# The first turn of a product-key memory: moving the second turn's ranking, one table split and the filler matmuls

**Profiler page.** How to read it: one execution, slowest core, us unless ns; L and a number is a source line. 1 busy time by engine, 2 the same in 40 slices (tenths; PEclk the granted TensorE clock), 3 DMA queues, 4 the chain that set the end, 5 groups by cost and what they waited for, 6 DMA issues and landing times. The chain is left out here.

```text
span 814.1 us, 14488 instructions; the slowest of 8 cores (810.3 to 814.1 us)
## 1 busy us (share of the span) xinstructions
PE 768.9 (94%) x4200; PEld 537.7 (66%) x4200; DVE 704.5 (87%) x2018; ACT 663.0 (81%) x1348; POOL 600.1 (74%) x697
## 2 busy tenths in 40 slices
PE   7977789999999999999999999999999999998886
PEld 6937456767676767676767676767676767676565
DVE  7796679999999999999999999999999997756546
ACT  7623789999898999998989999989899999975541
POOL 1631698888888888888888888888888888863410
PEclk7799699999999999999999999999999999999989
DMA  9200000020002000200020002000200000000000
GB/s 231 89 1 1 1 1 0 1 105 1 2 1 104 2 1 2 104 2 1 2 104 1 1 1 104 1 1 2 104 1 1 1 1 2 1 0 2 1 1 14
DMA packets 4520, 20.23 MB, mean 25 GB/s; under 512 B 2207, under 2 KB 2790, under 8 KB 3386
## 3 DMA queue, kind: packets, MB, share of 16 engines
q1 hardware_dynamic: 4442, 19.30, 6.9%
HBM read 19.04 MB, written 0.26 MB: 24 GB/s over the span
## 5 line engine op out<-in xcount | busy, mean ns | idle before, releaser
L982 POOL TENSOR_TENSOR k_wlow<-k_w,k_whigh 128x512 fp32r<-128x512 f32 x384 | 493.9, 1309 | 83.5 <-ACT k_whigh L1259 83.4
L1448 DVE SCALAR_TENSOR_TENSOR k_w<-bank,k_ew 128x512 f32<-128x512 f32 x512 | 345.1, 679 | 23.5 <-PE bank L1068 14.0
L1255 ACT ACTIVATE k_ew<-bank 128x512 f32<-128x512 f32 x512 | 298.4, 596 | 9.9 <-PE bank L1037 7.4
L1259 ACT ACTIVATE k_whigh<-k_w 128x512 fp32r<-128x512 f32 x384 | 242.3, 631 | 41.2 <-DVE k_w L1448 38.5
L1060 PE MATMUL bank<-k_whigh,k_thigh 128*128 128x512 f32 x384 | 216.2, 563 | 4.0 <-ACT k_kvs L1271 3.6
L1037 PE MATMUL bank<-k_pieces,k_sel 128*128 128x512 f16 x512 | 198.8, 390 | 8.5 <-DVE k_w L1448 7.4
L1068 PE MATMUL bank<-k_wlow,k_thigh 128*128 128x512 f32 x384 | 154.9, 403 | 0.3 <-POOL k_wlow L982 0.3
L1065 PE MATMUL bank<-k_whigh,k_tlow 128*128 128x512 f32 x384 | 154.1, 401 | 0.0
L1063 PE MATMUL bank<-k_w,k_table 128*128 128x512 f32 x256 | 133.3, 602 | 0.0
L1037 PEld LDWEIGHTS bank<-k_pieces,k_sel 128*128 128x128 f16 x512 | 54.1, 106 | 92.6 <-issue 46.6
L1060 PEld LDWEIGHTS bank<-k_whigh,k_thigh 128*128 128x128 f32 x384 | 74.9, 195 | 26.9 <-issue 16.9
(11 more groups left out here) (303 smaller groups left out, 1127.1 us busy)
## 6 DMA issues: line engine op xcount, KB each, us to landing
k_table<-in_table SPq DMA_DIRECT2D x8, 2048.0 KB, 8.6
k_sel<-in_pair_sel SPq DMA_DIRECT2D x1, 512.0 KB
wtab<-in_w_tables SPq DMA_DIRECT2D x1, 288.0 KB, 3.1
bxcx<-in_ssm_bc SPq DMA_DIRECT2D x1, 256.0 KB, 3.0
wk<-in_wq_pk_keys SPq DMA_DIRECT2D x1, 256.0 KB, 5.0
out<-h SPq DMA_DIRECT2D x2, 128.0 KB, 2.0
e_w<-in_w SPq DMA_DIRECT2D x1, 130.0 KB
wq<-in_wq SPq DMA_DIRECT2D x1, 128.0 KB
```

The lines of the kernel that those rows point to most:

```text
L982: G.tensor_tensor(wlow[:, r, :], wt[:, r, :], whigh[:, r, :].bitcast(F32), ALU.subtract).then_inc(s["wlow"], 1)
L1255: A.activation(ew[:, g % 4, :], Z[g % 4][:], ACT.Exp).then_inc(s["exp"], 1)
L1259: A.activation(whigh[:, g % RING, :], wt[:, g % RING, :], ACT.Copy).then_inc(s["whigh"], 1)
L1448: V.scalar_tensor_tensor(wt[:, g % RING, :], Z[g % 4][:], -SHIFT, ew[:, g % 4, :], ALU.is_ge, ALU.mult).then_inc(s["weight"], 1)
```

**Timings so far.**

- time, median of 3 executions: 819.2 us (817.64 to 829.43)
- profiled execution: its own time, span of the slowest core (core 5): 815.91 us, 814.1 us
- spans of the eight cores: 810.3 to 814.1 us
- mean granted TensorE clock of the cores: 0.968 to 0.984
- busy over the whole span, core 5: PE 94%, DVE 87%, ACT 81%, POOL 74%
- one rest of a tile on POOL (L982): 1309 ns, 24 in a turn
- one selection of a tile on DVE (L1448): 679 ns, 32 in a turn

**Task.**

```python
h = tokens_layer(...)                              # (16, 512, 64)
h = h + state_space_layer(layernorm(h))
h = h + memory_layer(layernorm(h))                 # the layer that the diff touches
h = h + window_attention(layernorm(h))
h = h + mixture_of_experts(layernorm(h))

def memory_layer(x):                               # 8 heads, 64 keys per half, 4096 values per head
    q = (x @ Wq).reshape(b, n, HEADS, DIM) * DIM ** (-0.5)
    # product keys: two halves of 64 scores, the 16 best of each,
    # the 16 best of their 256 sums, softmax over these
    sim = einsum('pbnhd,pkhd->pbnhk', (x @ Wq_pk) split in two halves, pk_keys)
    scores, idx = top_k(sim, 16)
    score = scores[0][..., :, None] + scores[1][..., None, :]
    final_scores, pk_idx = top_k(score, 16)
    w = softmax(final_scores)
    k = einsum('bnhk,bnhkd->bnhd', w, keys_table[ind])
    v = einsum('bnhk,bnhkd->bnhd', w, values_table[ind])
    return causal_softmax_attention(q, k, v) @ Wo
```

**Modification.** Only the beginning of the layer and turn 0 are changed; turns 1 to 15 keep their order.

- PE: the score matmuls of turn 1 move from ahead of the loop to tile 1 of turn 0. The 37 fillers behind the scores of turn 0 are no longer in one run: 10, then 9, 7, 5, 4 and 2, each group behind a wait for a step of the ranking of turn 0. Four more stand behind the first transposes.
- ACT: the copy of turn 1's scores moves to tile 2.
- DVE: the steps of turn 1's ranking up to tile 17 stand two tiles later, the later ones stay. Three memsets move from the stage's begin to behind the ranking of turn 0.
- POOL: the rest of the second half of the first table is formed at the stage's begin. In turn 0 the candidates stand at tile 11 (were at 9) and the bound at 18 (was at 19).

```diff
--- before.py
+++ after.py
@@ -981,17 +981,17 @@
                 r = g % RING
                 G.tensor_tensor(wlow[:, r, :], wt[:, r, :], whigh[:, r, :].bitcast(F32), ALU.subtract).then_inc(s["wlow"], 1)
 
+            raw, high, low = half_table(t, 1)
+            G.tensor_tensor(low, raw, high.bitcast(F32), ALU.subtract).then_inc(s["firstlow"], 1)
             combine(0)
             offsets(0)
             inverse_pieces(0)
-            raw, high, low = half_table(t, 1)
-            G.tensor_tensor(low, raw, high.bitcast(F32), ALU.subtract).then_inc(s["firstlow"], 1)
             for n in range(N):
                 for jp in range(JT):
                     if n + 1 < N:
-                        if jp == 9:
+                        if jp == (9 if n else 11):
                             combine(n + 1)
-                        if jp == 19:
+                        if jp == (19 if n else 18):
                             offsets(n + 1)
                         if jp == 27:
                             inverse_pieces(n + 1)
@@ -1157,14 +1157,23 @@
             pe.wait_ge(s["xlow"], 1)
             for i in range(2 * TT):
                 scores(0, i)
-            warm_up(nc, k, 37)
+            warm_up(nc, k, 10)
+            pe.wait_ge(s["ranked"], 1)
+            warm_up(nc, k, 9)
+            pe.wait_ge(s["cands"], 1)
+            warm_up(nc, k, 7)
+            pe.wait_ge(s["finals"], 1)
+            warm_up(nc, k, 5)
+            pe.wait_ge(s["offsets"], 1)
+            warm_up(nc, k, 4)
+            pe.wait_ge(s["hi"], 1)
+            warm_up(nc, k, 2)
             pe.wait_ge(s["xlow"], B)
             turn_pieces(0, 0)
+            warm_up(nc, k, 4)
             for jp in range(AHEAD):
                 pair_scores(jp)
             turn_pieces(0, 1)
-            for i in range(2 * TT):
-                scores(1, i)
             for n in range(N):
                 m, ahead = n - 1, n + 1 < N
                 for jp in range(JT):
@@ -1185,6 +1194,9 @@
                     if jp in (24, 26) and ahead:
                         turn_pieces(n + 1, (jp - 24) // 2)
 
+                    if g == 1:
+                        for i in range(2 * TT):
+                            scores(1, i)
                     for i in range(4):
                         if SCORES_AT <= jp < SCORES_AT + 2 and n + 2 < N:
                             scores(n + 2, 4 * (jp - SCORES_AT) + i)
@@ -1306,11 +1318,12 @@
             for g in range(AHEAD - 1):
                 exps(g)
             copy_pieces(0, 1)
-            copy_scores(1)
             for n in range(N):
                 m, ahead = n - 1, n + 1 < N
                 for jp in range(JT):
                     g = n * JT + jp
+                    if g == 2:
+                        copy_scores(1)
                     if jp == 31 and n + 2 < N:
                         copy_scores(n + 2)
                     if m >= 0:
@@ -1491,9 +1504,6 @@
                      16: [(select_next, 0), (select_next, 1)], 17: [(select_next, 2), (select_next, 3)],
                      21: [(bounded, 0)], 23: [(low, 0), (low, 1)], 24: [(sum_tops, 0)], 25: [(inverse, 0)]}
             ch.link(V.memset(shift[:], 0.0))
-            for half in range(2):
-                ch.add(V.memset(ks[half * D:(half + 1) * D, 1 - half, :], 0.0))
-            ch.link(V.memset(zp[:, :, 3:, :], 0.0))
             for b in range(B):
                 at = slice(b * S, (b + 1) * S)
                 e.wait_ge(s["xhigh"], b + 1)
@@ -1501,7 +1511,11 @@
             for at in sorted(STEPS):
                 for step, i in STEPS[at]:
                     step(0, i)
+            for half in range(2):
+                ch.add(V.memset(ks[half * D:(half + 1) * D, 1 - half, :], 0.0))
+            ch.add(V.memset(zp[:, :, 3:, :], 0.0))
             weights(0)
+            ch.wait()
             for n in range(N):
                 m, ahead = n - 1, n + 1 < N
                 for jp in range(JT):
@@ -1516,7 +1530,7 @@
                             if jp == at["add"]:
                                 att_add(m, it)
                     if ahead:
-                        for step, i in STEPS.get(jp, ()):
+                        for step, i in STEPS.get(jp if n or jp > 19 else jp - 2, ()):
                             step(n + 1, i)
                     if n // B + 1 < H:
                         for i, (high_at, low_at) in enumerate(PART_AT):
```

**Estimate beforehand.** Small DVE and ACT steps bound the begin; DVE, then POOL, the loop. Overlapping gains of 2.5 us at the begin and 1.5 at the bound sum to 4 us: 815.0 us expected, 811.5 to 818.5.

**Effect.** The edit saved 0.55% of the run time.

The changed kernel takes 813.66 us (median of 7 executions, 812.41 to 816.68) against 818.95 us before (median of 7): a ratio of 0.9945, with a 95% interval of 0.9924 to 0.9966. Its profiled execution took 813.17 us. The ratios, the mean spans and the times of the experiments leave out slow executions, in which the cores of one die have a lower granted clock than the others and the time is some per cent longer.

The account below looks back on a forecast made before the run.

Parts of the forecast that it names:

- 2.5 us at the layer's begin: Layer's begin: DVE's earlier start, idle time filled with selections, POOL's earlier start and the clock, overlapping, sum to 2.5 us.
- 1.5 us at the bound of turn 1: Bound of turn 1: one tile earlier on POOL, most of DVE's 1.92 us and PE's 1.42 us waits go.
- the share of the clock: Layer's begin: spread fillers keep the clock nearer 1.00 than 0.50, worth about 1 us in transposes and scores.
- the 3 us that the forecast left for them: Begin and bound: what the moved instructions bring of the 4 us gain, beside about 1 us for the clock.
- one rest less ahead of the bound: POOL's queue in turn 0: the bound stands one tile earlier, removing most of DVE's 1.92 us wait.
- The memsets: Layer's begin on DVE: memsets hold DVE up, so moving them starts the chain about 0.45 us earlier.
- The idle times that the prediction read: Turn 0: DVE idles 4.10 us until turn 1's scores are copied; POOL waits 3.94 us for its first high part.
- Up to 2.8 us earlier: POOL's start on its first rest in turn 0: at about 88.5 us instead of 91.34, up to 2.8 us earlier.
- The wait at the bound: Bound of turn 1: most of DVE's 1.92 us wait for POOL and PE's 1.42 us behind it go.
- The way to a slower kernel: Bound of turn 1: ranking two tiles later makes finals late, DVE waits longer, PE stalls, clock falls: about 821 us.

**Why the prediction was right.**

The prediction said 815.0 us, a gain of 4 us out of two places, 2.5 us at the layer's begin and 1.5 us at the bound of turn 1. It is 813.66 us. From the layer's first instruction to DVE's fifth selection of a tile the median core is 2.3 us faster, to the first selection of turn 1 it is 4.0 us faster, and the mean span of all eight cores is 4.7 us shorter. Both places gave about what was said. That the sum came so close is in part luck: the share of the clock came out larger than forecast, and the moved instructions by themselves gave less than the 3 us that the forecast left for them.

**The main cause.** In the first turn POOL, which forms the rest of three tiles in four at 1.31 us each, works behind the other engines, and its step for the bound of turn 1 is queued behind these rests. Before, DVE waited for that step (1.9 us on every core), and PE behind DVE (1.4 us). The change brings DVE to the bound 3.5 us earlier (42.4 us from the layer's begin for 45.9), by two roughly equal parts that meet in this one wait. The step of the bound one tile earlier, nothing else changed, took 2.3 us off the mean span of the cores. The scores and the ranking of turn 1 moved into the tiles of turn 0, nothing else changed, took off 2.4 us: DVE and POOL do tiles in time in which they stood idle, and the fifth selection comes 1.5 us earlier. Undone singly in the changed kernel, the first cost 1.05 us and the second 1.3 us of the 4.7 (standard errors about 0.3 us each). Over cores with nearly the same clock, turn 1 started 1.8 us earlier with the first alone, 1.4 us with the second alone, and 2.2 us with the whole change. That each is worth less when the other is there is what a shared wait would look like; no run has just these two together, so how they add up is argued and not shown.

**A step's place in a queue.** The prediction counted on one rest less ahead of the bound. That is what came: 14 rests for 15, and the bound back at its old tile comes 1.3 us later. The Trainium skill, PSUM — Partial Sum Buffer, section Engine vs sequencer instructions, says the queues of ScalarE, VectorE and GpSimdE are strict first in, first out. The trace agrees: the final sixteen were ready at 40.6 us, and POOL took up the bound at 45.2 us, when its rest for tile 18 had ended. On the price of a rest, the Trainium skill, GPSIMD Engine Reference, section 3.1 (Elementwise), gives about 2.6 cycles for an element of a two-input operation; at 1.2 GHz an estimate for 512 elements is 1.1 us. The trace has 1.31 us, and the measured number is the one used.

**The memsets.** Put at 0.45 us from the gap between ACT's copy and DVE's step. At the same clock the first selection came 0.35 us earlier in a kernel with everything of the change but the moved scores (18.17 us for 18.52), and 0.35 us later again with the memsets and the table's rest put back. POOL's first rest of a tile moved by the same 0.36 us then (20.62 and 20.98 us), so the table's rest, which the prediction gave no price, shows no effect of its own there. How much of the 0.35 us reaches the end isn't shown: the mean span was 1.0 us longer with both put back, with a standard error of 0.35 us, and 3.2 us more of a core's span lay at the lower level of the clock.

**The clock was mis-sized.** The prediction gave it 1 us and tied it to the filler matmuls, spread out behind waits. Two things came out otherwise. First, the clock gives more: at nearly one pattern of the clock the whole change brings 2.0 to 2.7 us by the start of turn 1, and in the medians of the eight cores 4.0 us, so an estimated 1.3 to 2 us come with the shorter stretches at 1.2 GHz. Between the fifth and the eleventh selection a core of the changed kernel took 7.5 us where the stretch at the lower level there was 6.8 us long (it began 1.4 us ahead of the fifth), and 6.4 us where it was 3.4 us long (begun 0.8 us ahead). Second, the fillers aren't what brings most of it: with all 37 in one run again, 4.4 us more of each core's span lay at 0.50, and the kernel lost 0.5 us in the mean span, with a standard error of 0.3 us. I read this as a clock that costs where PE sets the pace and little while PE waits for the ranking. A stall taken away raises the clock too: before, seven of eight cores fell to 0.50 for 3.4 us just behind the stall at the bound; with the bound's step one tile earlier, or in the changed kernel, none. The eighth core gives the price. Of the kernel before, cores 4 and 6, alike in their clock up to the bound and there at 45.97 and 45.92 us, have these rows of 110 to 125 us:

```profile
110.00:125.00 15.00, 12.44 (x66) 7.72 (x64) 12.00 (x22) 12.61 (x25) 13.29 (x17) 1.00 0.00 1
...
110.00:125.00 15.00, 12.61 (x60) 7.95 (x58) 11.20 (x21) 11.91 (x23) 13.06 (x17) 0.89 0.00 1
```

Core 4, which kept 1.00, started turn 1 at 59.1 us and core 6 at 59.7. So 3.4 us at 0.50 there cost 0.6 us, which is what the earlier step of the bound gained beyond the wait itself: alone, at the clock of these cores, it brought the bound 1.2 us and turn 1 1.8 us forward. The granted clock of 110 to 125 us in the other cores, one row for each of cores 0 to 3; first before, then after:

```profile
110.00:125.00 15.00, 12.60 (x59) 7.90 (x58) 11.14 (x21) 11.93 (x24) 13.05 (x18) 0.89 0.00 1
...
110.00:125.00 15.00, 12.60 (x61) 8.33 (x61) 11.10 (x21) 12.35 (x24) 13.04 (x18) 0.89 0.00 1
...
110.00:125.00 15.00, 12.62 (x61) 8.21 (x60) 11.03 (x21) 12.14 (x23) 13.06 (x17) 0.89 0.00 1
...
110.00:125.00 15.00, 12.62 (x61) 8.35 (x61) 11.74 (x21) 12.33 (x24) 13.06 (x17) 0.89 0.00 1
```

```profile
110.00:125.00 15.00, 13.51 (x70) 8.35 (x70) 13.54 (x33) 14.16 (x28) 13.85 (x16) 1.00 0.01 2
...
110.00:125.00 15.00, 13.52 (x70) 8.46 (x69) 13.59 (x33) 14.18 (x28) 13.85 (x16) 1.00 0.01 2
...
110.00:125.00 15.00, 13.69 (x71) 8.26 (x69) 13.30 (x23) 13.93 (x27) 14.46 (x18) 1.00 0.01 2
...
110.00:125.00 15.00, 13.52 (x70) 8.41 (x68) 13.55 (x29) 14.18 (x29) 13.85 (x16) 1.00 0.01 2
```

In each row the clock is the number behind the five busy times: 0.89, then 1.00. That the stall made the clock fall is inferred from this order, not tried with the clock held.

**The rows came from an unusual core.** The idle times that the prediction read, 4.10 us on DVE and 3.94 us on POOL, are those of core 5, the slowest. The other core with a first long stretch at 0.50 (core 0) has nearly the same; the remaining six have 2.5 and 2.1 us. "Up to 2.8 us earlier" for POOL's first rest came out as 2.6 us in the median (20.1 for 22.8) and 4.5 us on core 5.

**The wait at the bound.** The prediction had most of the 1.92 us and of PE's 1.42 us go. On three cores DVE still waits 0.67 us; on the other five it doesn't wait. PE has no wait of that kind behind the bound any more. A few tiles on PE waited for the halves that DVE writes, before too; core 5 of before, then core 7 of after:

```profile
117.73 1.03 PE L1027 MATMUL bank<-k_ident,k_halves 128*128 128x128 f16 x8 [0.99 <-DVE k_halves L1435]
...
114.98 0.62 PE L1027 MATMUL bank<-k_ident,k_halves 128*128 128x128 f16 x8 [1.30 <-DVE k_halves L1448]
```

Before, that wait is 0.99 us on every core, so with the 1.4 us PE stood idle for 2.4 us in these tiles. After, five cores wait 0.55 us for DVE ahead of the bound and 1.3 us for the halves, 1.85 us together; the other three wait 0.7 us for a rest of POOL and 0.43 us for the halves, 1.1 us together. So 1.1 to 1.9 us of idle PE remain there, in part in other places.

**The way to a slower kernel** was that the ranking, two tiles later, would reach POOL too late. It didn't: POOL comes for the final sixteen 1.6 us after DVE has finished them on three cores and 1.1 us after on five. That room is less than one more rest of 1.31 us on the five.

What stays open: how large the share of the clock is beyond the estimate of 1.3 to 2 us, and how much of it belongs to each part. The level differs from core to core and execution to execution of one kernel, and no experiment here holds it fixed.

**What to carry to other kernels.**

Where an engine is behind the others and also does a small step that others wait for, look at how many of its bulk operations stand ahead of that step in its queue: one place earlier took one operation (1.3 us here) off the wait, and it does so only while the step's own inputs are ready by then. When two edits feed the same wait, don't add their gains as measured alone: here they gave 2.3 and 2.4 us alone, and 4.7 us together with the two smaller parts, the fillers and the begin, whose undoing cost 0.5 (not clear of the noise) and 1.0 us. And read idle times from several cores before putting a sum on them; here the slowest core had one of the two longest.

**What the runs showed of the hardware.**

- The stretches at the 1.2 GHz level fell at other places of the same code on different cores of one execution: of the kernel before, six cores had 6.8 us and two had 13.7 us at the begin of turn 0, and four had 3.4 us and four 6.8 us at the layer's begin. They started turn 1 up to 2.1 us apart: at 58.7 us (3.4 and 6.8 us), at 59.1 to 59.7 (6.8 and 6.8) and at 60.8 (3.4 and 13.7).
- A stretch of 3.4 us at the 1.2 GHz level behind the stall at the bound cost 0.6 us (59.7 us for 59.1 on two cores alike up to there).
- Of a core's whole span, (1 - mean granted clock) x 2 x span, the time at the lower level in the mean over cores and executions, was 38.3 us before and 29.7 us after. With single parts undone it was 30.2 (bound), 32.9 (begin), 33.7 (scores) and 34.1 us (fillers): the kernel with the most of it, the one with the fillers put back, lost the least time (0.5 us for 1.05, 1.0 and 1.3), though with standard errors of about 0.3 us.
- The slowest of eight cores hides effects of 2 us: moving the scores and the ranking alone took 2.4 us off the mean span, and the ratio of the times was 0.9986, with an interval that includes 1.
